# Statistics and normalising of the first chunk moved inside the fourth group's factors

## The chip, the cores and the metric

The kernel runs on one core of one Trainium2 chip. The metric is the device time of one execution in microseconds.

## The reference

The program computes one block of a vision-transformer tower. Its first part makes a state-space kernel K, which is then the hidden state h of 16 batches x 128 rows x 1024 columns:

```python
V = jnp.exp(dtA[:, :, None] * ell)
K = 2.0 * jnp.einsum('chn,hnl->chl', Cc, V).real
...
h = K
h = h + attention(layernorm(h), wq, wk, wv, wo)   # 32 heads, rotary, causal
h = h + ffn_int8(layernorm(h), qweight_t, wscale, bias)
```

The change lies wholly in the first part and in how it is interleaved with the first steps of the attention: the layernorm of h and the product of the normed rows with wv.

## The kernel before, in words

**Two stages.** The program has a first block (state-space kernel, weight preparation, layernorm of the rows and value product) and a second (attention and feed-forward). The rows of h leave the first block in an order that suits neither engine, so they go through memory on the chip's HBM: TensorE computes them in 16 groups (q = 0 to 15, `NCH`), each of 8 channels (`HC`), each group in two halves g = 2q and 2q + 1 of four channels; ScalarE evacuates a half from PSUM to `kst` (`evacuate`, L743), SP stores it to `k_dram` (`group_stored`, L440), and a chunk of 128 rows is loaded back to `kl` or `kl2` (`load_rows`, L181).

**Factors of a group** (`factors`, VectorE, in the order of the code): two products of magnitudes `mags` and `mags2` (each reads a table in PSUM), the factor `fa` (reads PSUM), the sum `mags + mags2` (both in SBUF), the factor `fb` (reads PSUM). TensorE's 16 matmuls of the group (L847) wait for `f1_rdy` of both factors and for the sum.

**Path of a chunk of rows.** VectorE takes the statistics (`rows_statistics`: two BATCH_NORM_STATS2 at L214, an aggregate at L218), GpSimd the inverse root in seven one-column steps (`inverse_root`, L243 and L246), VectorE normalises in place (`rows_normed`, L222), ScalarE writes a half-precision high part (`rows_high`, L257), GpSimd the low part, the difference (`rows_low`, L262), SP turns both by two DMA transposes (`turn_rows`, L198) and stores them (`store_rows`, L203). TensorE then multiplies them by the value matrix (`values_in_parts`, `values`, `product`, L282): 48 matmuls of 128 x 512, in two parts (weight tiles 0 to 3, then 4 to 7), each part for both column halves.

**Preparation of the weights.** Each tile j of the value matrix (j = 0 to 7) is scaled and split: ScalarE scales it (L752) and writes its high half (L754) in `highs`, GpSimd subtracts and writes its low half (L497) in `lows`, signalled by `tile_low`. `highs` of tile j waits for `tile_low` of tile j - 2. `HALVES_AT` says in which group tiles are prepared: tiles 0 and 1 ahead of all, 2 to 4 in q = 0, 5 to 7 in q = 1. The scale of a matrix comes from its column sums (`scale`, VectorE L632 and L157 to L161, for the output matrix at q = 3), signalled by `scale_rdy`. Chunk 0's value product writes the PSUM bank in which the output matrix's sums stood, so it waits for that scale (`scale_rdy` at 2), and for all eight `tile_low`.

**Angles.** The tables of the exponentials are made for a quarter of the channels at a time. At q = 3 VectorE computes the angles of the next quarter (`first_angles`, `second_angles`, `block_angles`: eleven short instructions at L528 to L550), ScalarE their sines (`sines`), and at q = 4 VectorE the tables (`step_tables`, `block_tables`), which the fifth group's factors need.

**The order around the change** is written out by hand, engine by engine, and each engine runs its own list in order. At q = 3 VectorE: factors, statistics of chunk 0, `first_angles`, normalising of chunk 0, the other angles, scale of the output matrix. At q = 1 GpSimd: low halves 5 and 6, root of chunk 0, low half 7, low part of the rows. ScalarE at q = 1: evacuations and high halves 5 to 7; at q = 3: first evacuation, high part of the rows, second evacuation, sines. SP at q = 3: stores of both halves, then the transposes and the store of chunk 0. TensorE runs the value product of chunk q - 4 ahead of the matmuls of group q, from q = 4 on.

Of the kernel before, what the change touches and what calls it, by code (L numbers as in the profile page):

```python
# [53 lines left out]
def vit_block(nc, x, log_dt, B, inv_A_real, A_imag, wq, wk, wv, wo, w8, wscale, bias, consts, out):  # L54
    NB, H, L = out.shape
    NA = L // P
# [14 lines left out]
    with ExitStack() as ctx:  # L71
# [187 lines left out]
        def rows_low(pool, n, rows_, halves):  # L259

            pool.wait_ge(x_high, n + 1)
            pool.tensor_tensor(both(halves, 1), split(rows_), both(halves, 0), ALU.subtract).then_inc(x_low, 1)  # L262
# [24 lines left out]
        def values(pe, n, turned, hf, ks=range(NA)):  # L287

            if n == LAST_ROWS:
                pe.wait_ge(last_turned, 16)  # L290
            else:
                for f in sorted({k // 4 for k in ks}):
                    pe.wait_ge(rows_turned[f], 16 * (n + 1))
            if n == 0 and hf == 0 and 0 in ks:
                pe.wait_ge(tile_low, NA)
                pe.wait_ge(scale_rdy, 2)
            if 0 in ks:
                need(pe, v_low, 2 * (n - 1) + hf + 1)
            return product(pe, V, hf, values_bank(n, hf), lambda k: turned[:, k // 4, 0, k % 4], lambda k: turned[:, k // 4, 1, k % 4], v_full, ks)
# [9 lines left out]
        xs_rows = xs[:].rearrange("p r n -> p (r n)")  # L309

        with ExitStack() as s12:
# [83 lines left out]
            def rows_of(n):  # L395

                return (kl, kl2)[n % 2][:]
# [63 lines left out]
            @block.gpsimd  # L461
            def _(pool):
                n = [0]

                def chain(ins):

                    n[0] += 1
                    ins.then_inc(chain_s, 1)
                    pool.wait_ge(chain_s, n[0])

                def fraction(out_, scale_):

                    chain(pool.tensor_scalar(out_, frac, scale_, None, ALU.mult))
                    chain(pool.tensor_scalar(par[:, 0], out_, ROUND, None, ALU.add))
                    chain(pool.tensor_scalar(par[:, 0], par[:, 0], ROUND, None, ALU.subtract))
                    pool.tensor_tensor(out_, out_, par[:, 0], ALU.subtract).then_inc(frac_rdy, 1)

                pool.memset(ones[:], 1.0).then_inc(ones_rdy, 1)
                pool.memset(vh[:, :, HD:HD + 1], 1.0).then_inc(ones_set, 1)
                pool.wait_ge(consts_in, 16)  # L480
                pool.wait_ge(params_in, 64)
                chain(pool.tensor_scalar(first_b, first_b, column(C_SIGN2), None, ALU.mult))
                chain(pool.tensor_scalar(second_b, second_b, 2.0, None, ALU.mult))
                pool.wait_ge(turn_rdy, 2)
                fraction(f16, 16.0)
                pool.wait_ge(frac_rdy, 1)
                fraction(f128, 128.0)
                pool.wait_ge(frac_rdy, 2)
                chain(pool.tensor_tensor(par[:, 0], er, er, ALU.mult))
                chain(pool.tensor_tensor(par[:, 1], ai, ai, ALU.mult))  # L490
                pool.tensor_tensor(col(15), par[:, 0], par[:, 1], ALU.add).then_inc(plain_rdy, 1)

                def lows(js):
                    for j in js:
                        _, dst = scaled_tile(j)
                        pool.wait_ge(tile_high, j + 1)
                        pool.tensor_tensor(dst[:, :, 1], staged(j).rearrange("p (f n) -> p f n", f=2), dst[:, :, 0],  # L497
                                           ALU.subtract).then_inc(tile_low, 1)

                lows(FIRST_HALVES)  # L500
                for q in range(NCH - 1):
                    if q >= 4:
                        inverse_root(pool, q - 3, 0)
                        rows_low(pool, q - 3, rows_of(q - 3), xs_rows)
                    lows(HALVES_AT.get(q, ())[:2 if q == 1 else None])
                    if q == 1:
                        inverse_root(pool, 0, 0)
                        lows(HALVES_AT[q][2:])
                        rows_low(pool, 0, rows_of(0), xs_rows)
                inverse_root(pool, NCH - 4, 0)  # L510
                rows_low(pool, NCH - 4, rows_of(NCH - 4), xs_rows)
                inverse_root(pool, NCH - 3, 0)
                lows(HALVES_AT[NCH - 1][0:1])
                rows_low(pool, NCH - 3, rows_of(NCH - 3), xs_rows)
                lows(HALVES_AT[NCH - 1][1:2])
                inverse_root(pool, NEXT_LAST, 0)

            @block.vector
            def _(dve):
# [140 lines left out]
                def factors(q):  # L660
                    e, within = q // 2, slice(q % 2 * HC, (q % 2 + 1) * HC)
                    if q % 2 == 0:
                        dve.wait_ge(x_in[e % 2], 32 * (e // 2 + 1))
                    dve.wait_ge(tab_rdy, q + 1)
                    if q >= 2:
                        dve.wait_ge(k_full, (q - 1) * GP)
                    tq = ps_t[:, q % 2, 0:4 * HC * NA].rearrange("p (t h e) -> p t h e", t=4, e=NA)
                    for m, own, kind, done in ((mags, qtab, PT, pq_rdy), (mags2, stab, RT, rs_rdy)):
                        tt(m[:, q % 2], tq[:, kind].unsqueeze(3).to_broadcast([P, HC, NA, NS]),
                           own[:, hs(q)].unsqueeze(2).to_broadcast([P, HC, NA, NS]), ALU.mult).then_inc(done, 1)  # L670
                    if q >= 4:
                        rows_normed(dve, q - 3, rows_of(q - 3))
                    for f, part, kind in ((fa, 0, U), (fb, 1, W)):
                        if f is fb:
                            dve.wait_ge(pq_rdy, q + 1)
                            dve.wait_ge(rs_rdy, q + 1)
                            tt(mags[:, q % 2], mags[:, q % 2], mags2[:, q % 2], ALU.add).then_inc(sum_rdy, 1)
                        tt(f[:, q % 2], tq[:, kind].unsqueeze(2).to_broadcast([P, HC, NB, NA]),
                           xq[:, e % 2, part, within].unsqueeze(3).to_broadcast([P, HC, NB, NA]), ALU.mult).then_inc(f1_rdy, 1)

                for q in range(NCH):
                    p = q // CP
                    if q >= 4:
                        rows_statistics(dve, q - 3, rows_of(q - 3))
                    if q == 4:
                        step_tables(1)
                        block_tables(1)
                    factors(q)
                    if q >= 4:
                        values_low(dve, q - 4, 0)  # L690
                    if q == 3:
                        rows_statistics(dve, 0, rows_of(0))
                        first_angles(1)
                        rows_normed(dve, 0, rows_of(0))
                        second_angles(1)
                        block_angles(1)
                    if p in (1, 2):
                        if q % CP == 0:
                            first_angles(p + 1)
                            second_angles(p + 1)  # L700
                            block_angles(p + 1)
                        if q % CP == 1:
                            step_tables(p + 1)
                        if q % CP == 2:
                            block_tables(p + 1)
                    if q == NCH - 1:
                        rows_statistics(dve, NCH - 3, rows_of(NCH - 3))
                        rows_normed(dve, NCH - 3, rows_of(NCH - 3))
                    if q >= 4:
                        values_low(dve, q - 4, 1)  # L710
                    if q in SCALED_AT:
                        scale(SCALED_AT[q])
# [4 lines left out]
            def _(act):  # L717
# [71 lines left out]
                for q in range(NCH):  # L789
# [5 lines left out]
                    if q >= 4:  # L795
                        values_high(act, q - 4, 0)
                        highs(tiles)
                        values_high(act, q - 4, 1)
                    evacuate(2 * q)
                    if q in (0, 1):  # L800
                        copied(q + 2)
                    if q == 0:
                        highs(tiles[0:1])
                    if q == 3:
                        rows_high(act, 0, rows_of(0), xs_rows)
                    if q >= 4 and q + 2 < NCH:
                        copied(q + 2)
                    evacuate(2 * q + 1)
                    if q < 2:
                        highs(tiles[1 - q:])  # L810
                    if q == 3:
                        sines(1)
                        copied(4)
# [987 lines left out]
```

## Time and profile before

| | |
|---|---|
| Times of three runs | 964.23, 965.25, 966.33 us; median 965.25 |
| Profiled execution, its own time | 966.14 us |
| Span of the profile | 964.2 us |
| TensorE matmuls busy | 881.8 us (91%) |
| VectorE busy | 728.3 us (76%) |
| ScalarE, GpSimd busy | 491.7 us (51%), 483.1 us (50%) |
| Mean granted TensorE clock | 0.977 of full speed |

All times in rows are microseconds from the start of the span. In rows of the timeline the first number is the start, the second the duration (over all of the instructions where several are merged, their number behind "x"), then engine, line, operation and tiles (output <- inputs); square brackets give the engine's idle time just before and what ended it. PE is TensorE, PEld its weight load, DVE VectorE, ACT ScalarE, POOL GpSimd, SPq the queue of SP. Buffers that share memory have one name: `wt` in a row of VectorE may be `fb` or an angle buffer, `wf` may be `mags`, and `kl` is chunk 0 and chunk 1 alike.

### The profile page before, as it was taken

What the parts mean: (1) busy time and instruction counts of PE and PEld (TensorE: products, weight loads), DVE (VectorE), ACT (ScalarE), POOL (GpSimd) and SP (SyncE); (2) the same over time, 40 slices, a digit from 0 to 9 for tenths busy, and PEclk for the clock granted to TensorE, in tenths of its full rate; (3) what the DMA queues carried; (4) which work ended last, traced back from release to release, by engine and by line L of the source; (5) the groups of instructions that cost most, each with busy time, mean ns of one, the idle gap of its engine ahead of it and who ended that gap; (6) DMA issues with size and microseconds to landing.
All of it is one profiled execution on the core that took longest, in us unless ns stands there. A gap on an engine that the chain in (4) does not pass through costs nothing.

```text
span 964.2 us, 18994 instructions
## 1 busy us (share of the span) xinstructions
PE 881.8 (91%) x6976; PEld 452.7 (47%) x6976; DVE 728.3 (76%) x1398; ACT 491.7 (51%) x1053; POOL 483.1 (50%) x531
## 2 busy tenths in 40 slices
PE   1557999999999998999999999999999999999864
PEld 0254565565544443444445444544454445444431
DVE  7999879976531676778777787787777876878775
ACT  6874547565422575545445455454554554555520
POOL 3173326566634354546465455564554646545641
PEclk9888999999999999999999999999999999999978
DMA  8944784666775979988888878878899889887952
GB/s 331 401 134 118 201 219 131 191 190 189 214 192 153 212 156 202 174 160 149 160 161 154 160 134 170 166 152 154 154 155 167 140 166 164 148 167 136 164 111 65
DMA packets 370939, 165.50 MB, mean 172 GB/s; under 512 B 324640, under 2 KB 353056, under 8 KB 370848
## 3 DMA queue, kind: packets, MB, share of 16 engines
q1 hardware_dynamic: 370848, 164.30, 78.4%
q8 instruction: 55, 0.90, 0.4%
q14 instruction: 36, 0.29, 0.1%
HBM read 50.87 MB, written 33.69 MB: 88 GB/s over the span
## 4 chain that ended last, share of the span: by engine, by line
PE 50%; DVE 10%; DMA 3%; ACT 3%; POOL 3%; issue 2%; SPq 1%; ACTq 0%; DVEq 0%
PE pj L282 39%; PE pj L1618 4%; DVE negmax L1291 2%; PE sc L1597 2%; DVE sc L1289 2%; DMA xt<-x_dram 1%; ACT pr L1475 1%; PE ops L282 1%; PE ops L1607 1%; POOL wt L1146 1%; PE ops L1609 1%; PE ops L1608 1%; DMA xs<-x_dram 1%; SPq L1005 1%; DVE wt L1328 1%
## 5 line engine op out<-in xcount | busy, mean ns | idle before, releaser
L282 PE MATMUL pj<-wt,xt 128*128 128x512 f16 x1440 | 323.6, 381 | 13.6 <-DMA xt<-xs 8.3
L1146 POOL TENSOR_TENSOR wt<-pr,wt 128x512 f16<-128x512 f32 x128 | 153.0, 1196 | 205.4 <-ACT wt L1479 205.4
L1475 ACT ACTIVATE pr<-sc,negmax 128x128 f32<-128x128 f32 x512 | 145.8, 368 | 211.7 <-DVE negmax L1293 211.6
L282 PEld LDWEIGHTS pj<-wt,xt 128*128 128x128 f16 x1440 | 137.8, 98 | 174.6 <-issue 10.5
L282 PE MATMUL pj<-wt,ot 128*128 128x512 f16 x768 | 176.6, 384 | 3.0 <-DVE wt L1328 2.9
L282 PE MATMUL pj<-wt,xs 128*128 128x512 f16 x768 | 173.0, 379 | 1.8 <-DMA xs<-x_dram 1.8
L1146 POOL TENSOR_TENSOR qs<-qr,qs 128x512 f16<-128x512 f32 x64 | 87.0, 1360 | 73.8 <-ACT qs L1468 69.2
L282 PEld LDWEIGHTS pj<-wt,ot 128*128 128x128 f16 x768 | 73.4, 99 | 88.9 <-issue 4.6
L282 PEld LDWEIGHTS pj<-wt,xs 128*128 128x128 f16 x768 | 72.3, 97 | 84.3 <-issue 2.0
L1291 DVE TENSOR_REDUCE negmax<-sc 128x4 f32<-128x512 f32 x128 | 88.5, 691 | 4.4
L1289 DVE TENSOR_TENSOR sc<-sc,cst 128x512 f32<-128x512 f32 x128 | 88.0, 687 | 4.6 <-PE sc L1597 4.1
L1269 DVE SCALAR_TENSOR_TENSOR qr<-pj,coef,sinp 128x256 f32<-128x256 f32 x64 | 30.7, 480 | 77.8 <-ACT sinp L1456 39.9
L1479 ACT ACTIVATE wt<-pr 128x512 f16<-128x512 f32 x128 | 80.6, 630 | 5.9 <-DMA wt<-wt 1.9
L243 POOL TENSOR_TENSOR st<-st,cst 128x1 f32<-128x1 f32 x128 | 37.5, 293 | 72.7 <-DVE st L218 65.0
L497 POOL TENSOR_TENSOR wt<-wt 128x1024 f16<-128x1024 f32 x24 | 54.3, 2271 | 33.3 <-ACT wt L754 33.3
L1618 PE MATMUL pj<-wf,q8t 128*128 128x512 bf16 x240 | 58.4, 389 | 6.3 <-DMA q8t<-wt 6.3
L1607 PE MATMUL ops<-vh,wt 128*128 128x33 f16 x512 | 52.3, 179 | 12.9 <-DVE o L1303 9.1
L847 PE MATMUL ps_k<-wf,fa 128*128 128x128 f32 x256 | 52.2, 287 | 9.2 <-DVE wt L531 9.2
L262 POOL TENSOR_TENSOR xs<-kl,xs 128x1024 f16<-128x1024 f32 x14 | 41.4, 2958 | 31.9 <-ACT xs L257 31.9
L1607 PEld LDWEIGHTS ops<-vh,wt 128*128 128x128 f16 x512 | 43.2, 96 | 27.3 <-DMA wt<-wt 7.6
L1609 PE MATMUL ops<-vh,wt 128*128 128x33 f16 x512 | 51.6, 178 | 0.0
L1608 PE MATMUL ops<-vl,wt 128*128 128x32 f16 x512 | 51.6, 177 | 0.0
(176 smaller groups left out, 1323.6 us busy)
## 6 DMA issues: line engine op xcount, KB each, us to landing
kl<-k_dram SPq DMA_DIRECT2D x22, 512.0 KB, 4.4
k_dram<-kst SPq DMA_DIRECT2D x32, 256.0 KB, 3.0
x_dram<-xs SPq DMA_DIRECT2D x14, 512.0 KB, 3.0
vh_dram<-vh SPq DMA_DIRECT2D x16, 264.0 KB, 2.7
vh<-vh_dram SPq DMA_DIRECT2D x32, 132.0 KB, 2.7
wt<-in_L_attn_wv SPq DMA_DIRECT2D x8, 512.0 KB, 7.3
wt<-in_L_attn_wk SPq DMA_DIRECT2D x8, 512.0 KB, 15.1
wt<-in_L_attn_wq SPq DMA_DIRECT2D x8, 512.0 KB, 9.0
```

Of the source, the lines that this page charges most:

```text
L282: last = pe.matmul(bank, a(k), wt[:, m, k, hf, part], start=(k, n) == (0, 0), stop=(k, n) == (NA - 1, 2))
L497: pool.tensor_tensor(dst[:, :, 1], staged(j).rearrange("p (f n) -> p f n", f=2), dst[:, :, 0], ALU.subtract).then_inc(tile_low, 1)
L847: last = pe.matmul(o, f[:, q % 2, h].rearrange("p c a -> p (c a)"), mags[:, q % 2, h].rearrange("p s t -> p (s t)"), start=f is fa, stop=f ...
L1146: pool.tensor_tensor(out_, full, high, ALU.subtract).then_inc(done, 1)
L1289: dve.tensor_tensor(s4, s4, mask.unsqueeze(1).to_broadcast([P, 4, P]), ALU.add).then_inc(masked, 1)
L1291: dve.tensor_reduce(negmax[:, w], s4, AX_X, ALU.max, negate=True).then_inc(max_found, 1)
L1475: last = act.activation(pr[:, g % 2, j], sc[:, w % 4, j], ACT.Exp, bias=negmax[:, w, j:j + 1])
L1479: act.activation(psp[:, g % 3, 0], pr[:, g % 2].rearrange("p j t -> p (j t)"), ACT.Copy).then_inc(ph_rdy, 1)
L1607: pe.matmul(oview[:, g % 2, at:at + HD + 1], pt[:, g % 3, 0, j], vh[:, h], start=True, stop=False)
L1608: pe.matmul(oview[:, g % 2, at:at + HD], pt[:, g % 3, 0, j], vl[:, h], start=False, stop=False)
L1609: last = pe.matmul(oview[:, g % 2, at:at + HD + 1], pt[:, g % 3, 1, j], vh[:, h], start=False, stop=True)
L1618: last = pe.matmul(ffn_bank(b, hf), q8t[:, k], wf[:, k, hf * HALF:(hf + 1) * HALF], start=k == 0, stop=k == NA - 1)
```

## The change

Four lists of work are edited; no instruction is added or taken away.

- VectorE: at q = 3 the statistics of chunk 0 come inside the factors, between `fa` and the sum, and its normalising between the sum and `fb`.
- GpSimd: the root of chunk 0 comes ahead of low half 5 instead of behind low half 6, and the low part of the rows behind low half 5, ahead of low halves 6 and 7.
- ScalarE: the high part of the rows comes ahead of the first evacuation of q = 3, and high half 7 moves from q = 1 to right behind it.
- TensorE: the value product of chunk 0 waits for four low halves ahead of its first part and for all eight ahead of its second.

```diff
@@ values @@
-            if n == 0 and hf == 0 and 0 in ks:
-                pe.wait_ge(tile_low, NA)
+            if n == 0 and hf == 0:
+                pe.wait_ge(tile_low, max(ks) + 1)
+            if n == 0 and hf == 0 and 0 in ks:
                 pe.wait_ge(scale_rdy, 2)
@@ gpsimd @@
-                    lows(HALVES_AT.get(q, ())[:2 if q == 1 else None])
                     if q == 1:
                         inverse_root(pool, 0, 0)
-                        lows(HALVES_AT[q][2:])
+                        lows(HALVES_AT[q][:1])
                         rows_low(pool, 0, rows_of(0), xs_rows)
+                        lows(HALVES_AT[q][1:])
+                    else:
+                        lows(HALVES_AT.get(q, ()))
@@ vector, factors @@
                     for f, part, kind in ((fa, 0, U), (fb, 1, W)):
+                        if q == 3 and f is fb:
+                            rows_statistics(dve, 0, rows_of(0))
                         if f is fb:
...
                             tt(mags[:, q % 2], mags[:, q % 2], mags2[:, q % 2], ALU.add).then_inc(sum_rdy, 1)
+                        if q == 3 and f is fb:
+                            rows_normed(dve, 0, rows_of(0))
@@ vector @@
                     if q == 3:
-                        rows_statistics(dve, 0, rows_of(0))
                         first_angles(1)
-                        rows_normed(dve, 0, rows_of(0))
                         second_angles(1)
                         block_angles(1)
@@ scalar @@
+                    if q == 3:
+                        rows_high(act, 0, rows_of(0), xs_rows)
+                        highs(HALVES_AT[1][2:])
                     evacuate(2 * q)
...
-                    if q == 3:
-                        rows_high(act, 0, rows_of(0), xs_rows)
...
                     evacuate(2 * q + 1)
                     if q < 2:
-                        highs(tiles[1 - q:])
+                        highs(tiles[1 - q:3 - q])
```

## Rows read from the trace of the kernel before

**Rows 1.** Busy time by stretch: stretch, PE, PEld, DVE, ACT, POOL, granted clock, DMA share, GB/s.

```profile
76.69:81.00 4.31, 4.30 (x11) 1.56 (x12) 4.10 (x10) 0.00 (x0) 2.86 (x6) 0.50 0.87 273
...
90.10:105.00 14.90, 14.90 (x85) 8.93 (x86) 14.57 (x24) 8.46 (x15) 5.53 (x9) 1.00 0.71 196
```

**Rows 2.** Timeline of TensorE, 62 to 91 us.

```profile
62.97 0.49 PE L847 MATMUL ps_k<-wf,fa 128*128 128x128 f32 x2 [4.01 <-DVE wt L531]
...
68.05 0.39 PE L847 MATMUL ps_k<-wf,wt 128*128 128x128 f32 x2
76.69 12.63 PE L282 MATMUL pj<-wt,xt 128*128 128x512 f16 x48 [8.26 <-DMA xt<-xs]
90.09 0.49 PE L847 MATMUL ps_k<-wf,fa 128*128 128x128 f32 x2 [0.77 <-DVE wt L531]
```

**Rows 3.** Timeline of VectorE, 59 to 88 us.

```profile
59.29 2.49 DVE L531 TENSOR_TENSOR wf<-wf 128x1024 f32<-128x1024 f32 x1
...
62.84 1.27 DVE L214 BATCH_NORM_STATS2 st<-kl 128x6 f32<-128x512 f32 x2
...
64.27 0.64 DVE L531 TENSOR_TENSOR wt<-wk,cst 128x512 f32<-128x512 f32 x1
...
67.26 2.59 DVE L222 TENSOR_SCALAR kl<-kl,st 128x1024 f32<-128x1024 f32 x1 [1.17 <-POOL st L246]
69.77 0.41 DVE L531 TENSOR_TENSOR wt<-wk,cst 128x256 f32<-128x256 f32 x1
...
71.33 2.23 DVE L528 SCALAR_TENSOR_TENSOR wt<-wt 128x256 f32<-128x256 f32 x1
73.48 0.41 DVE L531 TENSOR_TENSOR wt<-wk,cst 128x256 f32<-128x256 f32 x1
...
74.60 0.68 DVE L632 TENSOR_REDUCE allmx<-pj 128x1 f32<-128x512 f32 x1
...
77.59 0.65 DVE L528 SCALAR_TENSOR_TENSOR qtab<-wt,stab 128x512 f32<-128x512 f32 x1
...
85.83 0.81 DVE L222 TENSOR_SCALAR kl<-kl,st 128x1024 f32<-128x1024 f32 x1
...
87.69 1.22 DVE L531 TENSOR_TENSOR wf<-wf 128x1024 f32<-128x1024 f32 x1
```

**Rows 4.** Timeline of GpSimd, 58 to 91 us.

```profile
58.57 2.13 POOL L497 TENSOR_TENSOR wt<-wt 128x1024 f16<-128x1024 f32 x1 [0.54 <-ACT wt L754]
...
64.43 1.71 POOL L243 TENSOR_TENSOR st<-st,cst 128x1 f32<-128x1 f32 x3 [0.66 <-DVE st L218]
...
67.18 2.12 POOL L497 TENSOR_TENSOR wt<-wt 128x1024 f16<-128x1024 f32 x1
71.02 2.26 POOL L262 TENSOR_TENSOR xs<-kl,xs 128x1024 f16<-128x1024 f32 x1 [1.72 <-ACT xs L257]
...
87.81 3.08 POOL L262 TENSOR_TENSOR xs<-kl,xs 128x1024 f16<-128x1024 f32 x1 [6.28 <-ACT xs L257]
```

**Rows 5.** The root of chunk 2 on GpSimd, its first three steps.

```profile
97.77 1.08 POOL L243 TENSOR_TENSOR st<-st,cst 128x1 f32<-128x1 f32 x3 [6.88 <-DVE st L218]
```

**Rows 6.** Timeline of ScalarE, 69 to 71 us.

```profile
69.89 1.06 ACT L257 ACTIVATE xs<-kl 128x1024 f16<-128x1024 f32 x1 [3.32 <-DVE kl L222]
70.85 0.58 ACT L743 ACTIVATE kst<-ps_k 128x512 f32<-128x512 f32 x1
```

**Rows 7.** Timeline of the SP queue, 71 to 76 us.

```profile
71.45 0.38 SPq L440 DMA_DIRECT2D k_dram<-kst  x1
...
73.30 2.73 SPq L198 DMA_TRANSPOSE xt<-xs  x2
```

**Rows 8.** Timeline of VectorE and GpSimd, 149 to 155 us (two low halves of the key matrix).

```profile
150.00 2.37 DVE L531 TENSOR_TENSOR wt<-wk,cst 128x256 f32<-128x256 f32 x1
152.40 2.12 DVE L542 TENSOR_SCALAR wt<-wt,cst 128x256 f32<-128x256 f32 x1
...
149.77 4.59 POOL L497 TENSOR_TENSOR wt<-wt 128x1024 f16<-128x1024 f32 x2 [1.93 <-ACT wt L754]
```

## The prediction

> **What bounds the kernel now.** I read the granted clock and busy times by stretch first. From 90.10 us on TensorE is busy for all of the stretch [rows 1], so whatever moves its first instruction there (the matmuls of the fifth group, q = 4) moves the end by as much, as long as the engines that feed it move with it. The change touches only what lies ahead of that, so I then read TensorE's own instructions from 62 to 91 us [rows 2]: it waits 4.01 us for VectorE before the fourth group (q = 3), works until 68.44, waits 8.26 us for the transposed rows of chunk 0, runs the 48 matmuls of chunk 0's value product in 12.63 us, and waits 0.77 us more for VectorE before the fifth group at 90.09. That last wait is the one that counts: **at 90.09 the late one is VectorE**, whose last factor ends just before; the value product ended at 89.32. A change that only brings the rows forward gains nothing at 90.09 unless VectorE's list gets shorter too.
>
> So VectorE's own order is next [rows 3]. From 59.29 to 77.59 the only idle time that its rows report is 1.17 us, for chunk 0's root. But three of its instructions there are longer than their kind: the sum of the magnitudes 2.49 us against 1.22 at 87.69, the normalising 2.59, a small angle step 2.23 (a neighbour of the same shape takes about 0.42), each beside a GpSimd tensor instruction that began before it [rows 4]: low half 5 at 58.57, low half 7 at 67.18, the rows' low part at 71.02. At 87.81 it is the other way: the rows' low part starts 0.12 us behind VectorE's sum and takes 3.08 us instead of low half 7's 2.12, so 0.96 more. The two engines shut each other out for a whole instruction; instructions that read PSUM (the factors) and the statistics show no such stretch. In the before, this and the root's wait cost VectorE 1.27 (sum) + 1.17 (wait) + 1.79 (normalising: next start 2.51 after it, against 0.81 us for the same instruction on chunk 1 at 85.83, of which some 0.09 overlaps the next: 0.72) + 1.80 (angle step) = **6.03 us** between 59.29 and 77.59.
>
> **The change, part by part.**
> *Statistics before the sum.* Chunk 0's rows must have landed by 59.29. The kernel before shows no wait for them at 62.84 [rows 3], which bounds the landing from above only: had it landed just then, the wait would be 3.5 us. By the code SP issues that load right behind the stores of the first group, while VectorE is at the third group's factors; I take no wait, an assumption that no row here carries. They start at 59.29 and take 1.43 us, so the sum starts at 60.72. GpSimd's root starts 1.59 us behind the statistics' start (62.84 to 64.43), so at 60.88, since the change puts it ahead of low half 5 and low half 4 has ended (low half 5 starts at 58.57 after an idle wait for ScalarE). The sum is thus clear of a low half: 1.27 us are saved. But the root's first step starts 0.16 us behind the sum, and is shut out by it. From first step to the normalising it took 2.83 us beside short angle steps, of which the first three steps cost 0.63 more than at 97.77 (1.71 against 1.08) [rows 4, 5], so 2.20 clean; with 0.63 to 0.96 of exclusion I take 0.96 (nearest row: a GpSimd instruction started 0.12 us behind the same sum). Normalising starts at 60.88 + 2.20 + 0.96 = **64.04**. VectorE had been ready at 61.85, so it idles 2.19 us where it had idled 1.17.
>
> The Trainium skill (SBUF — State Buffer, Who interferes with whom) says that the second to issue fully blocks until the first finishes, whatever its size. For the one-element steps of the root that means the whole rest of the sum, the 0.96; the row of the root beside short steps would say 0.63, and the total below would be 0.3 us less.
>
> *Normalising before the last factor.* Behind the root GpSimd has low half 5 ready (its high half is done: it ran at 58.57 before), exactly as low half 7 stood there before. It starts 0.08 us ahead of the normalising, which therefore costs 2.51 us again: next instruction at 66.55. That is now the last factor (1.13 to the next, reads PSUM, clear), so TensorE's fourth group starts at about **67.8 instead of 62.97**. This is the price of putting both steps ahead of the factor: 4.8 us on that start. The 16 matmuls took 62.97 to 68.44 = 5.5 us, so they end at 73.3.
>
> *ScalarE and SP.* ScalarE converts the rows at 66.67 (0.04 behind the normalising, as at 69.89), ending 67.73 [rows 6]; then high half 7, two passes of about 1.1 us, until 69.9, then the evacuations, the last at 73.3 to 73.9 (0.58). High half 7's new place costs nothing: TensorE is then still at q = 3. On SP the transposes are queued behind **both** stores of q = 3. Before, the second store was issued at 71.45 (0.38) and the transposes waited for GpSimd until 73.30 [rows 7]; now the second store waits for the last evacuation: 73.9 + 0.4 + 0.1 = 74.4 for the transposes, and with the 3.39 us from issue to TensorE's start (73.30 to 76.69) the rows are there at 77.8. So even the rows are 1.1 us later than before, although their normalising is 3.2 us earlier.
>
> *GpSimd's order.* The rows' low part starts at about 67.8, then low halves 6 and 7 directly behind it (their high halves done by 60.6 and 69.9). VectorE begins the angle steps of the next quarter at 67.68: eleven short instructions, all reading SBUF alone, 4.8 us clean (64.27 to 66.09, where the idle time of 1.17 begins; 69.77 to 71.33; the step at 71.33 clean 0.35; 73.48 to 74.60) [rows 3]. Before, they met one GpSimd instruction. Now they meet three in a row. What that does stands in the trace at 149.8 [rows 8]: with two low halves back to back, one angle step is shut out by each (2.37 and 2.12 us, against 0.41 and 0.35), and between two low halves exactly one gets through. Losses of 1.96, 1.77 and the 1.80 at 71.33, mean 1.84; three of them **5.5 us**.
>
> *The wait in two parts.* Low half 7 ended at 69.30, 7.4 us before the product; that wait was never the late one. It is now done at about 75.5, still ahead. Worth nothing; without cover it would cost at most the distance to the product's start, which is negative.
>
> **The sum.** VectorE's losses after: 2.19 (root) + 1.79 (normalising) + 5.5 (three steps) = 9.5 us, against 6.0 before: **+3.4 us**. Stated by places: angle steps 67.68 + 4.8 + 5.5 = 78.0; the scale of the output matrix (2.99 from 74.60 to 77.59, less 1.43 for chunk 1's statistics: 1.56) done at 79.5; this scale is also a wait of the value product, and with rows at 77.8 it is now the late one, so the product starts at about 79.6. Statistics of chunk 1 until 80.95 in place of 77.59; from there to TensorE's start it was 12.50 us, so the fifth group starts at **93.4** in place of 90.09. The product in between ends at 79.6 + 12.63 = 92.2, 1.2 us ahead. Its first 4.3 us ran at a granted clock of 0.50, the 1.2 GHz level, after the idle time [rows 1]; the idle stretch ahead of it is again 6 to 7 us, so I keep that length. All later work hangs on the same two engines, both later by the same 3.3, with TensorE full: the profiled execution's own 966.14 us (span 964.2 and 1.9 around it) becomes 969.5. That execution is 0.9 above the median of 965.25; on the median the forecast is **968.6**. About 0.2% (1.9 us) is what a measurement of this kernel can tell from no change.
>
> **The rivals.**
> *A, the forecast: 968.6* (own range +2.6 to +4.2: 967.9 to 969.5, from 0.63 or 0.96 at the root and 1.77 to 1.96 for each step). 64%.
> *B, one fewer exclusion: +1.5, 966.8.* A low half falls beside an instruction that reads PSUM or beside VectorE's idle time. Against it: eleven steps in a row and three GpSimd instructions ready in time. 8%.
> *C, no alternation: 965.3.* VectorE gets through all its short steps once the first has waited. Losses 2.19 + 1.79 + 1.8 = 5.8, VectorE 0.2 us earlier, but the rows at 77.8 and the 12.63 us product end at 90.4: no change. This is the mechanism on the other side of "slower", and decides if fewer than two of the three exclusions come. Against it: the pairs at 149.8. 10%.
> *D, not shut out at all: faster.* Root at 63.1, factor at 63.8, TensorE's fourth group at 65.0 to 70.5, stores and transposes at 71.6, rows at 75.0, product until 87.6, VectorE ready at 85: 2.5 us gained, 962.8. It wants the normalising to run in its clean time with low half 5 beside it. 4%.
> *E, the product becomes the late one: +3.8 to +5.3, 969.1 to 970.6.* If the clock stays at 1.2 GHz longer than 4.3 us in the product (it rose 4.3 us after the restart at 76.69), every further microsecond there costs half a microsecond; from 2.4 us more on the product ends behind VectorE. Or the landing of the rows at 59.29 is late. 10%. Something else on the slow side 4%.
>
> **How the numbers follow.** The predicted time is A's. A, B and E together hold 82%: the range 966.4 to 970.6. Slower by over 0.2%, from 967.2 on, is A, E and the rest, less the part of A near its low end: 0.76. Within: B, C and that part, 0.19. Faster: D, 0.05.
>
> **What the profile after would show.** Statistics at 59.3 and sum of 1.22 at 60.7; root's first steps about 2.0 us long; normalising of about 2.6 us at 64.0; TensorE's fourth group at 67.8; three angle steps of over 2 us beside the rows' low part and low halves 6 and 7; transposes issued at 74.4; the product's wait ended by VectorE's scale near 79.6; the fifth group at 93.4. The prediction is wrong if angle steps keep their 0.4 us beside the low halves, if the normalising takes 0.81 us, or if TensorE waits again later on and takes up the delay.

## The result and the profile after

| | before | after |
|---|---|---|
| Median of the runs, us | 964.6 (11 runs) | 968.66 (11 runs) |
| Ratio to before | | 1.0045, 95% interval 1.0034 to 1.0057 |
| Profiled execution, its own time (span) | 966.14 (964.2) | 968.38 (966.4) |
| Mean granted TensorE clock | 0.977 | 0.974 |
| VectorE busy, us | 728.3 | 731.9 |

The median of the changed kernel is 0.45% above that of the kernel before, 4.3 us by the ratio; the forecast was 3.35 us, a median of 968.6 on that of before. (The median of before moved from 965.25 to 964.6 with more runs; from there the forecast of 3.35 us would have read 968.0.)

Busy time by stretch of the kernel after (columns as in [rows 1]):

```profile
81.40:87.00 5.60, 5.60 (x15) 2.01 (x16) 5.39 (x13) 0.00 (x0) 3.30 (x7) 0.54 0.29 94
95.20:110.00 14.80, 14.80 (x84) 8.82 (x85) 14.46 (x24) 8.48 (x15) 5.43 (x9) 1.00 0.71 197
```

From the fifth group on TensorE is full as before. What happened ahead of it, first TensorE's timeline of the kernel after:

```profile
69.40 0.79 PE L853 MATMUL ps_k<-wf,fa 128*128 128x128 f32 x2 [5.53 <-DVE wt L534]
...
81.40 13.05 PE L282 MATMUL pj<-wt,xt 128*128 128x512 f16 x48 [6.51 <-DVE wscl L161]
95.11 0.49 PE L853 MATMUL ps_k<-wf,fa 128*128 128x128 f32 x2 [0.65 <-DVE wt L534]
```

The value product is now released by VectorE's scale (L161), not by the transposes as in [rows 2], and the fifth group, as before, by VectorE's last factor. VectorE's timeline:

```profile
50.22 1.22 DVE L534 TENSOR_TENSOR wf<-ps_t,qtab 128x1024 f32<-128x1024 f32 x1 [0.87 <-PE ps_k L853]
...
53.62 2.86 DVE L534 TENSOR_TENSOR wf<-wf 128x1024 f32<-128x1024 f32 x1
...
57.53 1.21 DVE L534 TENSOR_TENSOR wf<-ps_t,qtab 128x1024 f32<-128x1024 f32 x1
...
60.93 1.27 DVE L214 BATCH_NORM_STATS2 st<-kl 128x6 f32<-128x512 f32 x2
...
62.36 1.18 DVE L534 TENSOR_TENSOR wf<-wf 128x1024 f32<-128x1024 f32 x1
65.63 2.58 DVE L222 TENSOR_SCALAR kl<-kl,st 128x1024 f32<-128x1024 f32 x1 [2.09 <-POOL st L246]
68.13 1.21 DVE L534 TENSOR_TENSOR wt<-ps_t,xq 128x1024 f32<-128x1024 f32 x1
69.27 0.68 DVE L534 TENSOR_TENSOR wt<-wk,cst 128x512 f32<-128x512 f32 x1
69.98 2.23 DVE L539 TENSOR_SCALAR wt<-wt 128x512 f32<-128x512 f32 x1
72.25 2.50 DVE L531 SCALAR_TENSOR_TENSOR wt<-wt 128x512 f32<-128x512 f32 x1
74.67 2.34 DVE L534 TENSOR_TENSOR wt<-wk,cst 128x256 f32<-128x256 f32 x1
...
82.61 0.65 DVE L531 SCALAR_TENSOR_TENSOR qtab<-wt,stab 128x512 f32<-128x512 f32 x1
```

The sum is clean, that is, no GpSimd instruction holds it up (1.18 us against 2.49 in [rows 3]); the normalising is as long as before, the wait for the root 2.09 instead of 1.17, and three angle steps in a row take over 2 us where one did. GpSimd beside it:

```profile
53.27 5.20 POOL L498 TENSOR_TENSOR wt<-wt 128x1024 f16<-128x1024 f32 x2 [0.47 <-ACT wt L759]
62.52 1.98 POOL L243 TENSOR_TENSOR st<-st,cst 128x1 f32<-128x1 f32 x3 [4.05 <-DVE st L218]
...
65.54 2.12 POOL L498 TENSOR_TENSOR wt<-wt 128x1024 f16<-128x1024 f32 x1
69.38 2.55 POOL L262 TENSOR_TENSOR xs<-kl,xs 128x1024 f16<-128x1024 f32 x1 [1.71 <-ACT xs L257]
71.89 4.83 POOL L498 TENSOR_TENSOR wt<-wt 128x1024 f16<-128x1024 f32 x2
```

The rows' low part at 69.38 and the low halves 6 and 7 at 71.89 stand one to one beside the three long steps. On the SP queue the transposes wait behind the second store, as forecast:

```profile
73.77 2.16 SPq L441 DMA_DIRECT2D k_dram<-kst  x2
76.03 2.76 SPq L198 DMA_TRANSPOSE xt<-xs  x2
```

**The measure for what follows.** In this execution the fourth group's factors begin at 57.53, 1.65 us later than before (55.88), for a reason ahead of the change (below). I therefore read the change from the **distance** between the fourth group's first magnitude product and TensorE's first matmul of the fifth group: 90.09 - 55.88 = 34.21 us before, 95.11 - 57.53 = 37.58 us after: +3.37 us. The changed kernel was profiled only with the late start; x3_write_only below has the same lists up to the two low halves and started early, at 55.87, and its sum (1.18), root wait (2.09) and normalising (2.58) are those of the changed kernel.

### The profile page after: what moved, and what is told of

Its sections match the earlier page's. It is cut to its first block, busy times and chain, and to the rows that moved or that the text cites. A ratio compares the mean times of both kernels' runs of the same rounds, so it can differ in the third digit from the quotient of the medians.

```text
span 966.4 us, 18995 instructions
## 1 busy us (share of the span) xinstructions
PE 884.5 (92%) x6976; PEld 455.5 (47%) x6976; DVE 731.9 (76%) x1398; ACT 492.6 (51%) x1053; POOL 484.2 (50%) x531
## 4 chain that ended last, share of the span: by engine, by line
PE 48%; DVE 11%; DMA 4%; POOL 3%; ACT 3%; issue 2%; SPq 1%; ACTq 0%; DVEq 0%
PE pj L282 38%; PE pj L1624 4%; DVE negmax L1297 2%; DVE sc L1295 2%; PE sc L1603 2%; DMA xs<-x_dram 1%; ACT pr L1481 1%; PE ops L282 1%; PE ops L1613 1%; POOL wt L1152 1%; PE ops L1615 1%; PE ops L1614 1%; DVE hb L1325 1%; DMA xt<-x_dram 1%; POOL hb L1147 1%
## 5 line engine op out<-in xcount | busy, mean ns | idle before, releaser
L853 PE MATMUL ps_k<-wf,fa 128*128 128x128 f32 x256 | 54.3, 297 | 12.4 <-DVE wt L534 12.4
L1613 PE MATMUL ops<-vh,wt 128*128 128x33 f16 x512 | 52.3, 179 | 13.1 <-DMA wt<-wt 9.5
L853 PE MATMUL ps_k<-wf,wt 128*128 128x128 f32 x256 | 53.2, 292 | 0.0
L853 PEld LDWEIGHTS ps_k<-wf,fa 128*128 128x128 f32 x256 | 44.0, 209 | 17.7 <-DVE wt L534 15.4
```

The costliest lines, as they stand in the source:

```text
L853: last = pe.matmul(o, f[:, q % 2, h].rearrange("p c a -> p (c a)"), mags[:, q % 2, h].rearrange("p s t -> p (s t)"), start=f is fa, stop=f ...
L1613: pe.matmul(oview[:, g % 2, at:at + HD + 1], pt[:, g % 3, 0, j], vh[:, h], start=True, stop=False)
```

## The experiments

There are eleven runs. Two theories were held against each other. **Exclusion:** the time goes to VectorE instructions shut out by GpSimd's, as in the prediction. **Late fourth group:** the time goes because root and normalising ahead of the last factor delay TensorE's fourth group and with it stores, transposes and product. The table has the distance and the ratio; the text takes the runs one by one.

| run | distance, us | to before, us | ratio (95% interval) |
|---|---|---|---|
| kernel before; b0_same; b1_same | 34.21; 34.18; 34.20 | 0 | 1.0002 (0.9988 to 1.0016); 1.0012 (0.9996 to 1.0028) |
| kernel after; a1_same | 37.58; 37.56 | +3.4 | 1.0045 (1.0034 to 1.0057); 1.0034 (1.0018 to 1.0049) |
| x1_two_waits | 34.18 | 0.0 | 0.9998 (0.9984 to 1.0012) |
| x2_norm_behind | 36.38 | +2.2 | 1.0037 (1.0024 to 1.0051) |
| x3_write_only | 35.62 | +1.4 | 1.0029 (1.0015 to 1.0043) |
| x4_gated | 35.12 | +0.9 | 1.0027 (1.001 to 1.0043) |
| x5_vector_undone | 36.63 | +2.4 | 1.0039 (1.0023 to 1.0055) |
| x6_gpsimd_undone | 34.58 | +0.4 | 1.002 (1.0007 to 1.0032) |
| x7_scalar_undone | 35.55 | +1.3 | 1.0019 (1.0001 to 1.0037) |
| v1_apart | 31.60 | -2.6 | 0.9985 (0.9971 to 0.9999) |

### The normalising behind the last factor

```diff
                         if f is fb:
...
-                        if q == 3 and f is fb:
-                            rows_normed(dve, 0, rows_of(0))
...
                     if q == 3:
+                        rows_normed(dve, 0, rows_of(0))
                         first_angles(1)
```

> The changed kernel with the normalising of chunk 0 behind the last factor of the fourth group instead of ahead of it; all else as changed. Theory (VectorE's list sets the start of the fifth group): the last factor no longer waits for the root, so TensorE's fourth group starts 4 to 5 us earlier than in the changed kernel, but VectorE only saves the 1.13 us of root wait that the factor now fills; the three excluded angle steps stay, so the fifth group starts 1.1 us earlier than changed and the time is 1.0022 to 1.0035 of before. Rival (the late start of the fourth group is what costs): the time falls back by the whole 4 us, ratio 1.000.

TensorE's timeline of that kernel:

```profile
63.01 0.49 PE L852 MATMUL ps_k<-wf,fa 128*128 128x128 f32 x2 [4.24 <-DVE wt L534]
...
78.49 11.82 PE L282 MATMUL pj<-wt,xt 128*128 128x512 f16 x48 [10.01 <-DVE wscl L161]
92.19 0.49 PE L852 MATMUL ps_k<-wf,fa 128*128 128x128 f32 x2 [1.88 <-DVE wt L534]
```

The fourth group is back at its old place (63.01, as 62.97 in [rows 2]), and yet the fifth group is 2.17 us later than before: forecast 2.2. The product waits 10 us for the scale. A late fourth group is not what costs; only the 1.13 us that the factor fills of the root's wait came back. The ratio, 1.0037 (1.0024 to 1.0051), lies just above the 1.0022 to 1.0035 that I gave, and excludes the 1.000 of the late fourth group.

### Low halves 6 and 7 held back

```diff
+                        pool.wait_ge(z8_rdy, 2)
                         lows(HALVES_AT[q][1:])
```

> The changed kernel with one wait more: GpSimd starts low halves 6 and 7 only when the last angle step of the second quarter is done. Theory of exclusion: one angle step of over 2 us is left (beside the rows' low part); the two low halves fall beside the scale and the statistics, which are not shut out, and at most the last microsecond of the second beside the first table step. VectorE 2.7 to 3.6 us earlier than in the changed kernel, then the value product bounds the fifth group: ratio 1.000 to 1.001. Rival (late fourth group): ratio stays at 1.0045.

VectorE's timeline of that kernel:

```profile
69.89 2.24 DVE L540 TENSOR_SCALAR wt<-wt 128x512 f32<-128x512 f32 x1
72.17 0.69 DVE L532 SCALAR_TENSOR_TENSOR wt<-wt 128x512 f32<-128x512 f32 x1
...
75.80 0.68 DVE L636 TENSOR_REDUCE allmx<-pj 128x1 f32<-128x512 f32 x1
...
77.36 1.28 DVE L214 BATCH_NORM_STATS2 st<-kl 128x6 f32<-128x512 f32 x2
...
78.79 1.93 DVE L532 SCALAR_TENSOR_TENSOR qtab<-wt,stab 128x512 f32<-128x512 f32 x1
```

and GpSimd's:

```profile
75.97 4.21 POOL L498 TENSOR_TENSOR wt<-wt 128x1024 f16<-128x1024 f32 x2 [4.12 <-DVE wt L532]
```

One angle step is long instead of three; the low halves stand beside the scale and the statistics, which keep their times (75.80 to 77.36 is 1.56 as before), and the tail of the second costs the first table step 1.28 us. With one **wait more** the distance is 2.46 us shorter than after. Expected were 2.7 to 3.6 for VectorE; the table step, for which I had allowed at most a microsecond, is the difference. I had also expected the value product to bound the fifth group, and it did not: TensorE waited 1.12 us for VectorE behind it. The ratio came out above the forecast 1.001, at 1.0027 with an interval from 1.001 on; the local distance explains 0.9 of its 2.6 us, and the rest is taken up below.

### A fill in the place of two low halves

```diff
+                        if j in (6, 7):
+                            pool.memset(dst[:, :, 1], 0.0).then_inc(tile_low, 1)
+                            continue
```

> The changed kernel with GpSimd's low halves 6 and 7 replaced by a fill with zeros, which reads no SBUF; the low halves of two value tiles are left out of the computation. Theory (instructions of GpSimd that read SBUF and VectorE's with SBUF inputs shut each other out): the two angle steps of over 2 us beside low halves 6 and 7 go back to 0.4 us, VectorE is 3.6 us earlier, the scale is no longer the late one of the product's waits, the rows are, and the fifth group starts about 0.3 us later than before; ratio 1.000 to 1.001. Rival (the late fourth group and late stores cost the time): ratio stays at 1.0045.

VectorE, then GpSimd:

```profile
68.32 4.02 DVE L542 TENSOR_SCALAR wt<-wt 128x512 f32<-128x512 f32 x1
```

```profile
67.72 2.55 POOL L262 TENSOR_TENSOR xs<-kl,xs 128x1024 f16<-128x1024 f32 x1 [1.72 <-ACT xs L257]
70.22 1.84 POOL L499 MEMSET wt<- 128x1024 f16 x2
```

My forecast missed: the fills shut VectorE out as well. The one-input step at 68.32 stood still through the rows' low part **and both fills**, 4.02 us, until they ended at 72.06; between them it did not get through. So it isn't only a GpSimd instruction that reads SBUF that excludes such a step. The steps with two inputs came after the fills and were clean, so this run says nothing of them. The distance fell by 1.96 us instead of 3.6, because one step lost 3.6 us where three had lost 5.5, and the ratio is 1.0029 where I gave 1.000 to 1.001. The theory of a late fourth group (ratio unchanged, fourth group at 67.74) is not borne out by the distance, but the ratios' intervals overlap.

### Each engine's part undone

TensorE's part alone, on the kernel before:

```diff
-            if n == 0 and hf == 0 and 0 in ks:
-                pe.wait_ge(tile_low, NA)
+            if n == 0 and hf == 0:
+                pe.wait_ge(tile_low, max(ks) + 1)
+            if n == 0 and hf == 0 and 0 in ks:
                 pe.wait_ge(scale_rdy, 2)
```

> The kernel before with only TensorE's part of the change: the value product of chunk 0 waits for four low halves, then for all eight. Low half 7 ends 7.4 us before that product, so neither wait is ever the late one: ratio 1.000, product still released by the transposes, fifth group as late behind the fourth group's first factor as before (34.2 us). If this part carried any of the 0.45%, the ratio would be above 1.001.

Ratio 0.9998, distance 34.18: the two waits are worth nothing.

VectorE's part undone:

```diff
-                        if q == 3 and f is fb:
-                            rows_statistics(dve, 0, rows_of(0))
...
-                        if q == 3 and f is fb:
-                            rows_normed(dve, 0, rows_of(0))
...
                     if q == 3:
+                        rows_statistics(dve, 0, rows_of(0))
                         first_angles(1)
+                        rows_normed(dve, 0, rows_of(0))
```

> The changed kernel with VectorE's part undone: statistics behind the last factor, normalising behind the first three angle steps. The other lists as changed. By exclusions: the sum is clean (1.27 saved), the normalising is shut out by low half 5, and the rows' low part and low halves 6 and 7 shut out three of the remaining eight angle steps: two more than before. The fifth group starts 1.3 (saved) against 3.7 (added) = 2.4 us later than before, 36.6 us behind the first magnitude product of the fourth group; ratio 1.002 to 1.003. Rival (putting root and normalising ahead of the last factor is what costs): the fourth group starts at its old place or earlier, so ratio 1.000 or below.

```profile
71.93 2.23 DVE L531 SCALAR_TENSOR_TENSOR wt<-wt 128x256 f32<-128x256 f32 x1
74.08 2.34 DVE L534 TENSOR_TENSOR wt<-wk,cst 128x256 f32<-128x256 f32 x1
76.46 2.10 DVE L553 TENSOR_SCALAR wt<-wt 128x256 f32<-128x256 f32 x1
```

VectorE's timeline has the three long steps, further down the list, and the distance is 36.63 (forecast 36.6). TensorE's fourth group followed the third with 0.19 us of waiting, so nothing of the delay goes through it. **Without VectorE's part 2.4 of the 3.4 us are left: most of the slowdown comes with the order of GpSimd (and of ScalarE, below), and about 1 us with VectorE's.** The ratios, 1.0039 and 1.0045, cannot tell these two kernels apart.

GpSimd's part undone:

```diff
                     if q == 1:
+                        lows(HALVES_AT[q][:2])
                         inverse_root(pool, 0, 0)
-                        lows(HALVES_AT[q][:1])
+                        lows(HALVES_AT[q][2:])
                         rows_low(pool, 0, rows_of(0), xs_rows)
-                        lows(HALVES_AT[q][1:])
```

> The changed kernel with GpSimd's part undone: low halves 5 and 6, root, low half 7, rows' low part; the other lists as changed. By exclusions: the sum is shut out by low half 6 (about 2.4 us), the root waits for the sum, the normalising is clean because high half 7 isn't there yet, low half 7 and the rows' low part shut out two angle steps. Fourth group about 5 us later than before, fifth group 1.8 us later, 36.0 us behind the first magnitude product; ratio 1.001 to 1.003. Rival (the late fourth group costs by itself): as late a fourth group as in the changed kernel, so the same ratio, 1.0045.

```profile
62.35 1.78 DVE L534 TENSOR_TENSOR wf<-wf 128x1024 f32<-128x1024 f32 x1
66.21 0.81 DVE L222 TENSOR_SCALAR kl<-kl,st 128x1024 f32<-128x1024 f32 x1 [2.08 <-POOL st L246]
...
70.31 2.28 DVE L545 TENSOR_SCALAR wt<-wt,cst 128x256 f32<-128x256 f32 x1
72.62 2.23 DVE L531 SCALAR_TENSOR_TENSOR wt<-wt 128x256 f32<-128x256 f32 x1
```

VectorE's timeline has a clean normalising (0.81) and two long steps, as forecast, but the sum lost only 0.6 us: this execution's factors began at 57.53, 1.65 us later, while low half 6 kept its place and had nearly ended. So 34.58 instead of 36.0. The places of the exclusions were right, one size depended on when the group's factors start, which I had taken as fixed. By the same counting an early start would give the 36.0 of the forecast. No profile shows it, so the 0.4 us hold for the late start alone. Its fourth group started 10.68 us behind the first magnitude product, 3.6 us more than before, and the fifth group came only 0.4 us later, which speaks against the rival again.

ScalarE's part undone (high half 7 at q = 1, the high part of the rows behind the first evacuation):

```diff
-                    if q == 3:
-                        rows_high(act, 0, rows_of(0), xs_rows)
-                        highs(HALVES_AT[1][2:])
                     evacuate(2 * q)
...
+                    if q == 3:
+                        rows_high(act, 0, rows_of(0), xs_rows)
...
-                        highs(tiles[1 - q:3 - q])
+                        highs(tiles[1 - q:])
```

> The changed kernel with ScalarE's part undone: high half 7 at q = 1 and the high part of the rows behind the first evacuation of the fourth group; the other lists as changed. The rows' path gets later: the first evacuation waits for TensorE (about 71.2 us), so the rows' high part is some 4 us later than in the changed kernel, transposes about 75.1 instead of 74.4. By exclusions that is a gain: the angle steps are nearly done when the rows' low part starts, so none or one of them is shut out; low halves 6 and 7 then fall partly on the scale and the statistics, partly on two table steps. Fifth group 35.4 to 36.2 us behind the first magnitude product of the fourth group, 1.4 to 2.2 us earlier than in the changed kernel; ratio 1.001 to 1.004. Rival (the rows' path sets the time): the fifth group gets 0.7 us or more later than in the changed kernel, ratio 1.005.

VectorE, then GpSimd:

```profile
72.27 0.42 DVE L531 SCALAR_TENSOR_TENSOR wt<-wt 128x256 f32<-128x256 f32 x1
...
75.60 2.37 DVE L531 SCALAR_TENSOR_TENSOR qtab<-wt,stab 128x512 f32<-128x512 f32 x1
78.00 2.49 DVE L534 TENSOR_TENSOR stab<-wt,stab 128x512 f32<-128x512 f32 x1
```

```profile
73.21 2.13 POOL L262 TENSOR_TENSOR xs<-kl,xs 128x1024 f16<-128x1024 f32 x1 [7.01 <-ACT xs L257]
75.30 4.65 POOL L498 TENSOR_TENSOR wt<-wt 128x1024 f16<-128x1024 f32 x2
```

Forecast were a distance of 35.4 to 36.2 us and a ratio of 1.001 to 1.004; measured are 35.55 and 1.0019. This is the sharpest test: the rows' low part starts **later** against the fourth group's factors by 5.3 us (73.21 - 56.07 = 17.1; after, 69.38 - 57.53 = 11.9), and the fifth group comes 2.0 us **earlier**. All eleven angle steps are clean, and two table steps pay for low halves 6 and 7. The three parts do not add up: undoing VectorE's takes back 1.0 us of the distance, ScalarE's 2.0 and GpSimd's 3.0 (with the late start), out of 3.4, because each moves the same few meetings of the two engines.

### A version of my own

This version stands on the kernel before. TensorE's two waits and the high part of the rows ahead of the first evacuation are taken from the change; high half 7 stays at q = 1.

```diff
@@ gpsimd @@
-                    lows(HALVES_AT.get(q, ())[:2 if q == 1 else None])
                     if q == 1:
+                        lows(HALVES_AT[q][:1])
                         inverse_root(pool, 0, 0)
-                        lows(HALVES_AT[q][2:])
                         rows_low(pool, 0, rows_of(0), xs_rows)
+                        pool.wait_ge(z8_rdy, 2)
+                        lows(HALVES_AT[q][1:])
+                    else:
+                        lows(HALVES_AT.get(q, ()))
@@ vector @@
                     for f, part, kind in ((fa, 0, U), (fb, 1, W)):
+                        if q == 3 and f is fb:
+                            rows_statistics(dve, 0, rows_of(0))
...
                     if q == 3:
-                        rows_statistics(dve, 0, rows_of(0))
                         first_angles(1)
                         rows_normed(dve, 0, rows_of(0))
```

> A version of my own on the kernel before: statistics between the factor and the sum as in the change, but the normalising behind the first three angle steps as before; GpSimd: low half 5, root, the rows' low part, then a wait for the last angle step, then low halves 6 and 7; the high part of the rows ahead of the first evacuation. Theory of exclusion: the sum, the normalising and two of the three angle steps keep their clean times, only the rows' low part shuts out one step; fourth group at its old time, scale about 4 us earlier, transposes 3.5 us earlier, fifth group 3 to 4.2 us earlier than before; ratio 0.9955 to 0.997. If exclusion beside VectorE isn't what costs, the ratio is 0.999 to 1.000.

VectorE, then TensorE:

```profile
66.80 0.81 DVE L222 TENSOR_SCALAR kl<-kl,st 128x1024 f32<-128x1024 f32 x1 [0.36 <-POOL st L246]
...
69.09 2.23 DVE L532 SCALAR_TENSOR_TENSOR wt<-wt 128x256 f32<-128x256 f32 x1
...
75.35 1.93 DVE L532 SCALAR_TENSOR_TENSOR qtab<-wt,stab 128x512 f32<-128x512 f32 x1
```

```profile
64.71 0.49 PE L852 MATMUL ps_k<-wf,fa 128*128 128x128 f32 x2 [0.51 <-DVE wt L535]
...
74.50 13.45 PE L282 MATMUL pj<-wt,xt 128*128 128x512 f16 x48 [5.96 <-DMA xt<-xs]
89.12 0.49 PE L852 MATMUL ps_k<-wf,fa 128*128 128x128 f32 x2 [1.18 <-DVE wt L535]
```

The clean sum and normalising and the single long angle step are there. The distance is 2.61 us shorter than before, where I expected 3 to 4.2: the root's steps were slowed beside the angle steps so that 0.36 us of waiting stayed, and low half 7 reached into the first table step (1.28 us). The ratio is 0.9985, short of the 0.9955 to 0.997 forecast; its interval (0.9971 to 0.9999) is just below 1, so it is probably faster than the kernel before, by about 0.15%, and it is faster than the changed one by about 0.5%. The ratio alone would also fit the 0.999 that I gave for the case that exclusion isn't what costs; it is the distance and the clean steps that speak for exclusion.

### The same kernels again, and what lies outside the distance

> The kernel before itself, unchanged, as the measured one. It should come out at a ratio of 1.000 within 0.001, and its profile shows how far the start of the fourth group's factors (55.88 us in the first profile) varies from one execution to another: 55.9 or, as in three profiles of changed kernels, 57.5.

> The changed kernel itself, unchanged. Two questions. Its ratio should again be 1.003 to 1.006. And in its profile the fifth group should start 37.6 us behind the fourth group's first magnitude product. That product started at 55.8 us in five profiles and at 57.5 in five; where TensorE's clock rose at 47.7 us or before it was early, where it rose at 48.6 or later it was late. If that is chance, this profile can be either; in all of them the product's time should follow from when the clock rose.

> The kernel before itself, once more as the measured one. Ratio 1.000 within 0.0012. Fifth group 34.2 us behind the fourth group's first magnitude product. If the late start of the fourth group's factors (57.5 us) is chance and not tied to the change, it can show here too; three profiles of kernels with the order of before had the early one.

The distances repeat to 0.03 us; the two comparisons of the kernel before with itself came out at 1.0002 and 1.0012, those of the changed kernel at 1.0045 and 1.0034. Two things outside the distance differ from one execution to the next.

The first is the start of the fourth group's factors. It was 55.8 to 56.2 us in seven profiles and 57.45 to 57.8 in six. What decides is one instruction, the third group's sum. Before, it started ahead of low half 3, VectorE then GpSimd:

```profile
52.71 1.21 DVE L531 TENSOR_TENSOR wf<-wf 128x1024 f32<-128x1024 f32 x1
```

```profile
53.04 2.88 POOL L497 TENSOR_TENSOR wt<-wt 128x1024 f16<-128x1024 f32 x1 [0.47 <-ACT wt L754]
```

After, it started 0.35 us behind it (53.62 against 53.27, above) and took 2.86. In all 13 profiles (eleven runs, before and after) the order of these two starts goes with the early or the late start. In the changed kernel's profile VectorE got there late behind a wait for TensorE's first group (the 0.87 us at 50.22), which had run at a granted clock of 0.5, the 1.2 GHz level, until 49.0. In the early profiles that clock had risen by 47.7 us, in the late ones not before 48.6. That the clock is the cause is a reading of these 13 profiles; no run set it.

The second is a stretch near 375 us, before and after:

```profile
374.60:377.90 3.30, 3.30 (x10) 1.09 (x8) 0.83 (x4) 1.77 (x5) 1.31 (x2) 0.50 1.07 264
```

```profile
379.40:382.70 3.30, 3.30 (x17) 1.46 (x15) 1.58 (x6) 1.77 (x5) 1.31 (x2) 1.00 1.04 269
```

Both come behind the same 2.91 us wait of TensorE. Before, the granted clock was then 0.5, and 21 matmuls took 6.39 us; in b0_same they took 4.71 at full clock. The profiled execution after did not have this loss: it comes to the stretch 4.8 us behind before and leaves it 3.1 us behind. That is most of why its span is only 2.2 us longer although its fifth group is 5.0 us later; the remaining 0.9 us are made up in the last 90 us, and where in them no row here shows. The loss does not go with the change either: the 21 matmuls took 6.39 us in b1_same, x1_two_waits and v1_apart, 7.65 in a1_same, 6.04 and 6.11 in x2_norm_behind and x7_scalar_undone, and 4.71 in the other six profiles.

Whether the late start is chance stays **open**. It came in none of four profiles of kernels with the lists of before (x1_two_waits among them), and in six of nine with a changed list, though nothing ahead of it in any list was changed. It would fit the surplus of the ratios over the distances: the changed kernels from x2 to x7 and v1_apart are 0.5 to 1.7 us slower in the comparison than their distance says, and the changed kernel itself 0.9 us in its first comparison and none in its second.

## Why the prediction was right

The sum and the places of the losses were right, term by term:

- **What bounds the start of the fifth group** is VectorE's last factor, before and after. Each experiment's distance followed VectorE's list, in x7_scalar_undone even against the rows' path. This is shown.
- **The root's wait.** Forecast 2.19, measured 2.09. The first three steps took 1.98 against 1.08 clean, so the sum kept them out for 0.90 us; I had taken 0.96, and the lower bound of 0.63 would have been wrong.
- **The normalising.** Forecast 2.51 to the next start, measured 2.50. The sum, forecast clean, was.
- **Three angle steps.** 2.23, 2.50 and 2.34 us, the start-to-start losses 1.81, 1.81 and 1.93 against 1.84 each. Forecast 5.5, measured 5.55. With the other terms +3.37 us against a forecast +3.35.
- **Waits and queues.** With the 1.65 us of the late start added: fourth group forecast 69.45, measured 69.40; transposes 76.05 and 76.03; scale done 81.15, statistics behind it from 81.17; fifth group 95.05 and 95.11. The product took 13.05 us instead of 12.63, its granted clock low for longer, and still ended 0.65 us ahead of VectorE: rival E's direction, not its point.
- **The step that was not right** is the assumption that everything ahead of the change keeps its place from one execution to the next. It doesn't (55.9 or 57.5), and the agreement of medians, 968.6 forecast and 968.66 measured, is closer than the argument deserves: the measured ratio says 4.3 us in one comparison and 3.3 in the other, the mechanism 3.4. If the late start belongs to the changed lists and is not chance, part of the measured slowdown comes from something that the prediction did not have.
- **Statistics without a wait for the rows**, an assumption that no row carried: at 60.93 VectorE goes from the factor to the statistics without idle time. It held, in x2_norm_behind at 59.21 too.

Rival C (no alternation between the engines) is refuted for GpSimd's subtractions in every profile read here, but it was nearer the truth for fills: one step waited through everything and the rest ran clean. The range stated for A, +2.6 to +4.2, is wider than its own terms give: the root's 0.63 in place of 0.96 and three steps at 1.77 or 1.96 make +2.8 to +3.7.

## What to carry to other kernels

Where two engines shut each other out as here, a list's order decides the price: put the one's instructions beside those of the other that don't take part (here PSUM-reading factors, statistics, one-column steps), even if that delays them, and count the pairs rather than the busy time. Bringing a step forward helps only if the engine that is late at the next meeting point gets fewer of these pairs; here the rows' low part moved forward into eleven short steps, and holding GpSimd back with an extra wait gained 2.5 us on that. Measure such a change locally, between two instructions that bracket it: the distance repeated to 0.03 us where two comparisons of the same kernel differed by 0.1% (1 us) and single executions of the kernel before ranged from 959.84 to 969.99 us.

## What the runs showed of the hardware that was not expected

- GpSimd fills (0.9 us each, no input) shut out a one-input VectorE step of 512 columns, through two of them in a row: 4.02 us instead of 0.43. Between two GpSimd subtractions one VectorE step got through each time in these profiles.
- The one-column steps of the scale beside a low half kept their 0.15 us (x4_gated, where the scale still took 1.56 us in all), while the root's one-column steps on GpSimd waited 0.90 us for VectorE's sum.
- Two instructions whose starts lie 0.06 to 0.7 us apart went with 1.65 us of an execution, by which of them comes first; and the order went with the moment, up to 47.7 or from 48.6 us on, at which TensorE's granted clock rose.
